# One layer of a vision transformer: patches in six steps, the causal mask added by VectorE, and a new order of the queues

## The chip, the cores and the metric

The kernel runs on one core of a Trainium2 chip. The metric is the device time of one execution in microseconds. The engines are TensorE (PE, weight loads PEld), VectorE (DVE), ScalarE (ACT), GpSimd (POOL) and SyncE (SP, which only issues transfers).

## What is computed

For 128 images of 3 x 224 x 224, float32:

```python
h = layernorm(patches(x) @ W1 + b1) * ln_w + ln_b   # 14 x 14 patches of 16 x 16 x 3, D = 192
h = gelu(h) @ W2 + b2
h = concat([cls_tok, h])                            # 197 tokens
# 12 heads of 16; causal, all float32
score = q @ k.T / 4 + where(causal, -1e9, 0)
h = h + softmax(score) @ v @ wo.T
# feed-forward slot: a mixture of 8 LoRA experts (rank 16, top 2) on qkv, then plain attention
n = layernorm(h)
combine = top2(softmax(n @ Wg.T + bg))
qkv = n @ Wqkv.T + bqkv + 2 * (((n @ A + ba) * combine) @ Bm + combine @ bb)
h = h + softmax(q @ k.T / 4) @ v @ Wproj.T + bproj
```

## The kernel before

Images are worked on in 64 pairs. A pair has four row tiles: two halves (a = 0, 1; 99 and 98 tokens) of two images (b = 0, 1). Each engine has one queue, written out by hand as `body(i)`, in which stages of pairs i-1 to i+3 are mixed; it runs in a loop for pairs 2 to 60 and unrolled at both ends. Engines hand over by counting semaphores (`cnt`), and `held` arguments are the readers that must be done before a PSUM bank is written again.

**Patches.** `load_x` brings an image, channel by channel, into `xb`: partition = channel and row within the patch (48 of them), free = grid row and image column. `copy_x` (VectorE, L1268) copies the right half of each patch's columns to partitions 64 to 111, so that one matmul contracts 48 + 48 values; a row of ones at 48 carries the bias. `patch` (L541) then takes eight steps of 112 rows for each of the four tiles. A float32 matmul runs as two passes, so a block is 16 instructions in the trace.

**Attention.** `s` = 0 is the causal layer, `s` = 1 the second. q and k are cut into three bfloat16 parts (`high`, `remainder`, `cut_mid`, `cut_lo`), and `stack` (SP) copies them into `Qs` and `Ks`. Twelve groups of four heads go through pass 1: `pass1` (L695) writes scores to a slot of two PSUM banks (`z` = 0 or 1), `maximum` (VectorE, L1185) takes the row maximum of the four heads in one TENSOR_REDUCE of up to 788 elements. `max_cut` cuts the negated maximum in three parts, `turn_max` turns them, `copy_mT` (ScalarE) copies them and starts their transfer into `Qs`. `pass2` (L722) computes the scores again, transposed and with the maximum taken off, `exps` (ScalarE) takes the exponential, `zero` (GpSimd) clears what lies after the diagonal for `s` = 0, `av` (L743) multiplies with V. In pass 1 of the causal layer the mask comes from two bfloat16 matmuls ahead of the group (L676):

```python
for k in range(2):
    dst = ps[0:r, 2 * z + k, 0:2 * TOK].rearrange("p (h c) -> p h c", h=2)
    pe.matmul(dst[:, :, a * ROWS[0]:a * ROWS[0] + r], idb_s[0:r, 0:r],
              mask_s[0:r, which, 0:r].unsqueeze(1).to_broadcast([r, 2, r]), start=True, stop=False, ...)
```

**The stage that the prediction walks through.** On TensorE, near the end of `body`: `gate(i1, 1)`, several `pass2(1, i0, ..)` and `av(1, i0, ..)`, `v1(i2, 1)` (L601), then the twelve `pass1(0, i2, u, z)`, mixed with `qk2_start` (L647), `qk2` (L656, L657) and `turn_hw` (L638, L639) of pair i1, `turn_max(0, i2, 0)`, `av(1, i0, 4)` and two patch blocks. On VectorE beside it: `choose1` to `choose3` of pair i1 (L1228 to L1257, the routing, which waits for `gate`), whose result `turn_hw` turns; then `maximum(0, i2, 0..10)`, mixed with three `remainder(1, i1, ..)` (L1178) and `max_cut(0, i2, 0)` (L1193 to L1198). `pass1` u waits in each case for the maximum that last read its slot, `max_done[0]` at least u - 1.

On GpSimd a turn begins with `load_x(i3, 0, 0..2)`, `rsqrt(0, i2, 0)`, `zero` x2, `load_x(i3, 1, 0..2)`. 20 fills at the start (L1376) are VectorE's; `turn_h0`, ScalarE and the first load of channel 2 wait for them or for the row of ones.

Of the kernel before, what the change touches and what calls it, by code (L numbers as in the profile page):

```python
# [32 lines left out]
D = 192  # L33
# [12 lines left out]
SHIFT = 64  # L46
# [58 lines left out]
def vit_tower(nc, x, w1, w2, lnp, wqkv1, wo1, wgl, wqkv2, wlora, wo2, ident, identb, masks, marks, rank8, out):  # L105
    with ExitStack() as ctx:  # L106
# [12 lines left out]
        w1_s = sb("w1_s", [SHIFT + XR, QH, D])  # L119
# [8 lines left out]
        mask_s = sb("mask_s", [HALF + 1, 2, HALF + 1], BF16)  # L128
        rank_s = sb("rank_s", [HALF + 1, EXPERTS])

        xb = sb("xb", [SHIFT + XR, 2, GRID, IMG])
# [51 lines left out]
        bias_row = cnt("bias_row", 0)  # L183
        init_done = cnt("init_done", 0)
        wait_held = cnt("wait_held", 0)
        x_in = [cnt(f"x_in{b}", CHANNELS * 16) for b in range(2)]
# [61 lines left out]
        N_INIT = 20  # L248
# [16 lines left out]
        def _(sp):  # L265
# [59 lines left out]
            def body(i):  # L325
# [4 lines left out]
                if live(i0):  # L330
                    stack(1, i0, 2, 0)
                    stack(1, i0, 1, 2)
                    stack(1, i0, 2, 1)
                    stack(1, i0, 2, 2)
# [5 lines left out]
                if live(i1):  # L340
                    pack_sums(0, i1)
                    pack_heads(0, i1)
                    save_inverse(0, i1)
                if live(i_1):
                    store(i_1)
                if live(i1):
                    spread_sums(0, i1)
                if live(i2):
# [4 lines left out]
                    stack(0, i2, 1, 1)  # L353
                    stack(0, i2, 1, 2)
                    stack(0, i2, 2, 0)
                    stack(0, i2, 2, 1)
                    stack(0, i2, 2, 2)
                if live(i1):
# [3 lines left out]
                    stack(1, i1, 0, 2)  # L362
                    stack(1, i1, 1, 1)

            sp.dma_start(w1_s[:, :, :], w1).then_inc(w1_in.sem, 16)
# [21 lines left out]
        def _(pool):  # L388
            def load_x(n, b, c):
# [4 lines left out]
                if c == 2 and not later(n):  # L394
                    pool.wait_ge(bias_row.sem, 1)
                img = x[bass.ds(pool.snap(2 * n + b), 1)].rearrange("o c (g p) w -> c (o p) g w", p=PATCH)
                pool.dma_start(xb[PATCH * c:PATCH * (c + 1), b, :, :], img[c]).then_inc(x_in[b].sem, 16)  # L397

# [55 lines left out]
            def body(i):  # L454
# [4 lines left out]
                i3 = i + 3  # L459
                if live(i3):  # L460
                    load_x(i3, 0, 0)
                    load_x(i3, 0, 1)
                    load_x(i3, 0, 2)
                if live(i2):
                    rsqrt(0, i2, 0)
                if live(i1):
                    zero(i1, 0, 0)
                    zero(i1, 0, 1)
                if live(i3):
                    load_x(i3, 1, 0)  # L470
                    load_x(i3, 1, 1)
                    load_x(i3, 1, 2)
                if live(i1):
                    zero(i1, 1, 0)
                if live(i2):
                    rsqrt(0, i2, 1)
                if live(i1):
                    zero(i1, 1, 1)
                    zero(i1, 2, 0)
                    zero(i1, 2, 1)  # L480
                if live(i2):
                    rsqrt(1, i2, 0)
                if live(i1):
                    zero(i1, 3, 0)
                    zero(i1, 3, 1)
                    zero(i1, 4, 0)
                    zero(i1, 4, 1)
                    zero(i1, 5, 0)
                    zero(i1, 5, 1)
                if live(i_1):  # L490
                    divide(1, i_1)
                if live(i2):
                    rsqrt(1, i2, 1)
                if live(i0):
                    keep(1, i0)
                if live(i2):
                    cut_mid(0, i2, 0)
                if live(i1):
                    divide(0, i1)
                if live(i2):  # L500
# [5 lines left out]
                if live(i2):  # L506
                    keep(0, i2)
                if live(i1):
# [4 lines left out]
                if live(i1):  # L513
                    cut_mid(1, i1, 0)
                    cut_lo(1, i1, 0)
                    cut_mid(1, i1, 1)
                    cut_lo(1, i1, 1)
                    cut_mid(1, i1, 2)
                    cut_lo(1, i1, 2)

            for i in range(-3, LOOP_FROM):
                body(i)
            with pool.Fori(LOOP_FROM, LOOP_TO) as i:
# [6 lines left out]
        def _(pe):  # L530
# [4 lines left out]
            def patch(n, b, a, *held):  # L535
# [4 lines left out]
                for q in range(QH):  # L540
                    mm = pe.matmul(ps[0:HALF, 6 + b, a * D:(a + 1) * D],  # L541
# [920 lines left out]
```

## Time and profile before

| | |
|---|---|
| median of 3 runs | 4968.14 us (4965.29 to 4977.56) |
| the profiled execution | 4980.65 us, its span 4979.0 us |
| mean granted TensorE clock | 0.977 |
| busy: PE, DVE, ACT, POOL | 93%, 62%, 48%, 38% of the span |
| instructions | 127158 |

The profile is that of one execution. Busy time of an engine counts overlapping instructions once; the mean length of one instruction, given beside it, does not. A row of the timeline is a run of equal instructions: its start in us, the time from the start of the first to the end of the last, the engine, the line of the code, the operation, its operands and how many. The time in which the engine stood idle before it, and who released it, stand in brackets.

### The profile page before, as it was taken

Reading aid. Unit: us, or ns where it says so; the run is one execution under the profiler, and the core shown is the slowest. Engines: PE = TensorE matmul, PEld = TensorE weight load, DVE = VectorE, ACT = ScalarE, POOL = GpSimd, SP = SyncE. Lnnn points to the kernel's source line nnn. Section 1 sums busy time; section 2 is a strip of 40 time slices with the busy share of each in tenths; the row PEclk is TensorE's granted clock in tenths of the full one; section 3 lists DMA queues with packets and bytes.
Section 4 is the critical chain, followed back from the end, with each engine's and each line's share of the span. In section 5 each row is a group of like instructions: output and inputs, shape, how many; then the busy total and the mean of one; then the engine's idle time right before and its main releaser. Section 6 shows DMA issues by size and latency. Waiting matters only on the chain. (4 is left out here: it accounts for less than half of the span.)

```text
span 4979.0 us, 127158 instructions
## 1 busy us (share of the span) xinstructions
PE 4620.7 (93%) x41344; PEld 3756.8 (75%) x41344; DVE 3096.4 (62%) x7253; ACT 2408.9 (48%) x4414; POOL 1868.4 (38%) x2948
## 2 busy tenths in 40 slices
PE   5899999999999999999999999999999999999996
PEld 4677777777777777777777777777777777777774
DVE  4556666666666666666656656656666666666653
ACT  1444544544544544554554555445445455455452
POOL 2333443443433433433433433433333434333331
PEclk8899999999999999999999999999999999999997
DMA  3344444444544544544544544554444444444431
GB/s 65 67 87 89 86 86 88 88 85 87 89 84 86 89 85 86 88 87 84 89 87 85 89 87 84 89 88 80 88 90 81 88 89 84 87 89 86 86 80 41
DMA packets 504371, 419.97 MB, mean 84 GB/s; under 512 B 115646, under 2 KB 485445, under 8 KB 504318
## 3 DMA queue, kind: packets, MB, share of 16 engines
q1 hardware_dynamic: 468798, 337.86, 32.7%
q0 software_dynamic: 24576, 77.09, 12.7%
q10 hardware_dynamic: 10944, 4.33, 0.5%
q8 instruction: 31, 0.51, 0.0%
q14 instruction: 22, 0.18, 0.0%
HBM read 118.61 MB, written 21.80 MB: 28 GB/s over the span
## 5 line engine op out<-in xcount | busy, mean ns | idle before, releaser
L1185 DVE TENSOR_REDUCE mx<-ps 98x4 f32<-98x788 f32 (+2 forms) x1536 | 1288.1, 870 | 579.9 <-PE ps L695 575.8
L990 ACT ACTIVATE P<-ps 99x788 f32<-99x788 f32 (+2 forms) x1536 | 1082.2, 742 | 218.9 <-PE ps L722 195.2
L541 PE MATMUL ps<-w_s,xb 112*98 112x192 f32 x4096 | 774.2, 343 | 34.1 <-DVE xb L1268 33.7
L722 PE MATMUL ps<-Qs,Ks 99*99 99x197 bf16 (+2 forms) x6144 | 665.8, 245 | 134.9 <-DMA Qs<-mT 97.7
L695 PE MATMUL ps<-Ks,Qs 96*98 96x197 bf16 (+2 forms) x6144 | 738.2, 243 | 54.1 <-DVE mx L1185 30.8
L722 PEld LDWEIGHTS ps<-Qs,Ks 99*99 99x99 bf16 (+1 forms) x6144 | 534.5, 127 | 329.5 <-issue 205.9
L413 POOL CAST parts<-rest 128x396 bf16<-128x396 f32 x384 | 197.7, 515 | 1544.4 <-DVE rest L1178 1544.4
L541 PEld LDWEIGHTS ps<-w_s,xb 112*98 112x98 f32 x4096 | 721.7, 258 | 59.5 <-issue 53.3
L695 PEld LDWEIGHTS ps<-Ks,Qs 96*99 96x99 bf16 (+1 forms) x6144 | 550.9, 126 | 132.6 <-DVE mx L1185 80.5
L743 PE MATMUL ps<-P,V 128*32 128x197 f32 x12288 | 614.9, 318 | 37.6 <-POOL P L450 33.9
L980 ACT ACTIVATE O<-ps 128x197 f32<-128x197 f32 x768 | 258.2, 336 | 636.1 <-PE ps L743 626.6
L397 POOL DMA_DIRECT2D xb<-in_x x384 | 244.4, 637 | 763.5 <-PE ps L541 742.7
L955 ACT ACTIVATE parts<-ps 128x396 bf16<-128x396 f32 x384 | 192.1, 500 | 695.1 <-PE ps L657 399.9
L743 PEld LDWEIGHTS ps<-P,V 128*32 128x32 f32 x12288 | 324.9, 110 | 213.4 <-issue 89.5
L450 POOL TENSOR_SCALAR_AFFINE_SELECT P<-P 98x392 f32<-98x392 f32 x768 | 434.8, 582 | 27.9 <-ACT P L990 27.0
L612 PE MATMUL ps<-wo_s,packed 96*99 96x192 f32 (+1 forms) x2048 | 381.3, 334 | 28.6 <-POOL packed L436 18.4
L406 POOL TENSOR_TENSOR rstd<-ve,half_s 99x2 f32<-99x2 f32 x384 | 279.9, 729 | 283.7 <-DVE ve L1157 282.6
L417 POOL TENSOR_TENSOR parts<-rest,parts 128x396 bf16<-128x396 f32 x384 | 362.0, 943 | 25.7
L612 PEld LDWEIGHTS ps<-wo_s,packed 96*99 96x99 f32 (+1 forms) x2048 | 329.0, 168 | 51.1 <-issue 18.8
L592 PE MATMUL ps<-nT,wqkv_s 96*128 96x396 f32 x768 | 298.4, 513 | 1.8 <-ACT nT L947 1.2
L436 POOL TENSOR_TENSOR packed<-packed,spread 96x792 f32<-96x792 f32 x128 | 238.1, 1860 | 154.7 <-issue 86.4
L676 PEld LDWEIGHTS ps<-mask_s,idb_s 99*99 99x99 bf16 (+1 forms) x1536 | 175.9, 127 | 140.4 <-issue 83.7
(99 smaller groups left out, 6539.7 us busy)
## 6 DMA issues: line engine op xcount, KB each, us to landing
Qs<-parts SPq DMA_DIRECT2D x768, 99.0 KB, 3.3
Ks<-parts SPq DMA_DIRECT2D x768, 99.0 KB, 3.5
xb<-in_x POOLq DMA_DIRECT2D x384, 196.0 KB, 7.3
Qs<-parts SPq DMA_DIRECT2D x768, 49.5 KB, 2.7
Ks<-parts SPq DMA_DIRECT2D x768, 49.5 KB, 2.3
packed<-O SPq DMA_DIRECT2D x512, 74.2 KB, 2.7
spread<-inv_dram SPq DMA_DIRECT2D x512, 74.2 KB, 2.3
out<-outb SPq DMA_DIRECT2D x256, 73.5 KB
```

Source lines behind the costliest of these rows:

```text
L406: pool.tensor_tensor(rstd[which][:, 2 * b:2 * b + 2, :], ve[which][:, 2 * b:2 * b + 2, :], half_s[:, 0:2, :], ALU.pow).then_inc(rstd_done[ ...
L417: pool.tensor_tensor(parts[s][:, m, 2, :], rest[:, m, :], parts[s][:, m, 1, :], ALU.subtract).then_inc(lo_done[s].sem, 1)
L450: pool.affine_select(late[:, :, first:first + HALF], late[:, :, first:first + HALF], pattern=[[0, GH], [1, HALF]], compare_op=ALU.is_ge, f ...
L541: mm = pe.matmul(ps[0:HALF, 6 + b, a * D:(a + 1) * D], xb[:, b, 7 * a:7 * a + 7, q:q + PATCH * (GRID - 1) + 1:PATCH], w1_s[:, q, :], start ...
L592: mm = pe.matmul(ps[0:QK, 6 + m % 2, 0:PT], wqkv_s[0][:, c, m * QK:(m + 1) * QK], nT1[:, c, :], start=(c == 0), stop=(c == 1))
L612: mm = pe.matmul(ps[0:TR, 6 + b, a * D:(a + 1) * D], packed[s][0:k, c, image_cols(b, a * TR, (a + 1) * TR)], wo_s[s][0:k, c, :], start=(c ...
L695: mm = pe.matmul(dst, Qs[s][0:SR, hd, tile_cols(2 * b + a)], Ks[s][0:SR, hd, image_cols(b, 0, keys)], start=(s == 1), stop=True, skip_grou ...
L722: mm = pe.matmul(ps[0:r, 2 * z + h // 2, c0 + lo:c0 + TOK], Ks[s][0:SR + PARTS, hd, tile_cols(2 * b + a)], Qs[s][0:SR + PARTS, hd, image_c ...
L743: mm = pe.matmul(ps[32 * h:32 * h + 32, bank, lo:TOK], V[s][:, 2 * b + a, GH * g + h, :], P[:, (2 * v + a) % 4, h * TOK + lo:(h + 1) * TOK ...
L980: nc.scalar.activation(O[s][:, g, image_cols(b)], ps[:, AV_BANK[v], 0:TOK], ACT.Copy).then_inc(av_copied[s].sem, 1)
L990: nc.scalar.activation(dst, score_slot(z, ROWS[a], lo, TOK - lo), ACT.Exp, scale=SCALE).then_inc(exp_done[s].sem, 1)
L1185: dve.tensor_reduce(mx[0:ROWS[a], b, a, GH * g:GH * (g + 1)].rearrange("p (k h) -> p k h", k=2), score_slot(z, ROWS[a], 0, keys), AX_X, AL ...
```

## The change

- Patches: an image is loaded in four parts; the fourth is channel 2 again, eight columns further on, at partitions 48 to 63. `copy_x` makes three copies, to partitions 64 to 127. `patch` takes six steps of 128 rows. The bias comes from a bfloat16 matmul of ones with `b1_s`, which holds b1 cut in three parts at rows 0, 32 and 64.
- `causal` goes. For `s` = 0 `maximum` does, for each head, a TENSOR_TENSOR_REDUCE: scores from PSUM plus the mask (now float32 and of full width) into the new tile `masked`, with the maximum as a second result.
- The order of every queue is new. On TensorE the patch blocks move to `patch(i2, 0, 0)` at the head of the body, `patch(i2, 0, 1)` behind `turn_max(0, i1, 1)`, and `patch(i2, 1, 0)`, `patch(i2, 1, 1)` among `pass2(0, ..)`; `pass2(1, i0, 5, 1)` moves in among the groups of pass 1. On VectorE `copy_x(i3, 0)` moves ahead of `choose1(i1)` and `copy_x(i2, 1)` ahead of `moments(0, i2, 0)`. On GpSimd `cut_lo(1, i0, 2)` and four `zero` come ahead of the first loads, and the eight loads of a turn are spread.
- 16 of the fills move to GpSimd, behind the first loads.

```diff
-                for q in range(QH):
-                    mm = pe.matmul(ps[0:HALF, 6 + b, a * D:(a + 1) * D],
-                                   xb[:, b, 7 * a:7 * a + 7, q:q + PATCH * (GRID - 1) + 1:PATCH],
-                                   w1_s[:, q, :], start=(q == 0), stop=(q == QH - 1))
+                dst = ps[0:HALF, 6 + b, a * D:(a + 1) * D]
+                pe.matmul(dst, ones_b[:, :], b1_s[:, :], start=True, stop=False)
+                for q in range(STEPS):
+                    mm = pe.matmul(dst, xb[:, b, 7 * a:7 * a + 7, q:q + PATCH * (GRID - 1) + 1:PATCH],
+                                   w1_s[:, q, :], start=False, stop=(q == STEPS - 1))
...
+                skip = QH if c == CHANNELS else 0
+                pool.dma_start(xb[PATCH * c:PATCH * (c + 1), b, :, 0:IMG - skip],
+                               img[min(c, 2), :, :, skip:IMG]).then_inc(x_in[b].sem, 16)
...
+                px = xb[:, b, :, :].rearrange("p g (j q) -> p g j q", q=PATCH)
+                dve.tensor_copy(px[64:96, :, :, 0:6], px[0:32, :, :, 6:12])
+                dve.tensor_copy(px[96:128, :, :, 0:4], px[0:32, :, :, 12:16])
+                dve.tensor_copy(px[96:128, :, :, 4:6], px[32:64, :, :, 6:8]).then_inc(x_copied[b].sem, 1)
...
-                if s == 0:
-                    causal(z, a, a)
...
+                r, half = ROWS[a], GH * (u % 2)
+                if u > 1:
+                    dve.wait_ge(max_done[s].sem, max_done[s].at(n, u - 1))
+                elif later(n):
+                    dve.wait_ge(max_done[s].sem, max_done[s].at(n - 1, 11 + u))
+                hold_wait(dve)
+                for h in range(GH):
+                    last = dve.tensor_tensor_reduce(masked[0:r, half + h, 0:keys],
+                                                    ps[0:r, 2 * z + h // 2, (h % 2) * TOK:(h % 2) * TOK + keys],
+                                                    mask_s[0:r, a, 0:keys], 1.0, -BIG, ALU.add, ALU.max,
+                                                    accum_out=mx[0:r, b, a, GH * g + h:GH * g + h + 1])
+                last.then_inc(max_done[s].sem, 1)
```

TensorE's order from the gate on, new (arguments as `pass1(s, n, u, z)`, `pass2(s, n, v, a, z)`):

```python
gate(i1, 0); gate(i1, 1)
pass2(1, i0, 3, 1, 1); av(1, i0, 2); pass2(1, i0, 4, 0, 0); av(1, i0, 3)
pass2(1, i0, 4, 1, 1); pass2(1, i0, 5, 0, 0); v1(i2, 1)
pass1(0, i2, 0, 1); pass1(0, i2, 1, 0); qk2_start(i1, 0); turn_hw(i1)
pass1(0, i2, 2, 1); pass1(0, i2, 3, 0); qk2_start(i1, 1)
pass1(0, i2, 4, 1); qk2(i1, 0); pass1(0, i2, 5, 0); pass2(1, i0, 5, 1, 1); qk2(i1, 1)
pass1(0, i2, 6, 0); qk2_start(i1, 2); pass1(0, i2, 7, 1); qk2(i1, 2)
pass1(0, i2, 8, 0); pass1(0, i2, 9, 1); turn_max(0, i2, 0); pass1(0, i2, 10, 0)
av(1, i0, 4); pass1(0, i2, 11, 1)
# next body: patch(i2, 0, 0); av(1, i_1, 5); pass2(0, i1, 0, 0, 0); pass2(0, i1, 0, 1, 1); turn_max(0, i1, 1); patch(i2, 0, 1)
```

VectorE's order there: `copy_x(i3, 0)`, `choose1` to `choose3` (i1), `maximum(0, i2, 0..5)`, `remainder(1, i1, 0)`, `max_cut(0, i2, 0)`, `maximum` 6 and 7, `remainder` 1, `maximum` 8 and 9, `remainder` 2, `maximum` 10, and 11 in the next body.

GpSimd's order there: `divide(0, i1)`, `load_x(i3, 1, 1)`, the cuts of (0, i2, 0) and (0, i2, 1), `rsqrt(2, i1, 0)`, `keep(0, i2)`, `load_x(i3, 0, 3)`, `rsqrt(2, i1, 1)`, and `load_x(i3, 1, 2)`, `load_x(i3, 1, 3)` among the cuts of (1, i1).

## Rows read from the trace of the kernel before

**Rows 1.** Stretches: from:to, length; busy us of PE, PEld, DVE, ACT, POOL; PEclk; DMA.
```profile
2498.00:2573.00 75.00, 70.87 (x649) 57.81 (x648) 47.90 (x113) 37.80 (x70) 29.45 (x46) 1.00 0.48 87
```

**Rows 2.** Timeline of PE, 2500 to 2580: start, length of the run, instruction, count.
```profile
2501.64 0.85 PE L656 MATMUL ps<-nT,wqkv_s 105*128 105x396 f32 x2
...
2503.00 0.34 PE L676 MATMUL ps<-mask_s,idb_s 98*98 98x196 bf16 x2
...
2518.33 3.04 PE L541 MATMUL ps<-w_s,xb 112*98 112x192 f32 x16
2521.20 0.50 PE L557 MATMUL ps<-id_s,h0n 98*96 98x98 f32 x4
...
2567.80 0.87 PE L743 MATMUL ps<-P,V 128*32 128x197 f32 x16
2568.60 0.88 PE L722 MATMUL ps<-Qs,Ks 99*99 99x197 bf16 x8
...
2570.22 0.93 PE L647 MATMUL ps<-nT,wqkv_s 96*128 96x396 f32 x2
2570.99 0.85 PE L722 MATMUL ps<-Qs,Ks 99*99 99x197 bf16 x8
2571.67 1.47 PE L601 MATMUL ps<-wqkv_s,nT 96*99 96x192 f32 x8
2572.97 0.34 PE L676 MATMUL ps<-mask_s,idb_s 99*99 99x198 bf16 x2
2573.15 0.35 PE L695 MATMUL ps<-Ks,Qs 96*99 96x99 bf16 x4
...
2573.70 0.27 PE L638 MATMUL ps<-id_s,hw 99*128 99x99 f32 x1
...
2574.40 0.34 PE L676 MATMUL ps<-mask_s,idb_s 99*99 99x198 bf16 x2
...
2576.53 0.85 PE L656 MATMUL ps<-nT,wqkv_s 105*128 105x396 f32 x2
```

**Rows 3.** Waits, whole run: us in total, times, longest us.
```profile
PE ps L722 <- DMA Qs<-mT: 97.7, 58, 1.9
```

**Rows 4.** Timeline of DVE, 2500 to 2580.
```profile
2504.61 0.56 DVE L1178 TENSOR_TENSOR rest<-ps,parts 128x396 f32<-128x396 f32 x1
2505.09 0.17 DVE L1193 TENSOR_SCALAR mxp<-mx 99x24 bf16<-99x24 f32 x1
...
2506.02 0.57 DVE L1185 TENSOR_REDUCE mx<-ps 99x4 f32<-99x396 f32 x1
...
2517.56 0.25 DVE L1155 BATCH_NORM_AGGREGATE mv<-st 98x2 f32<-98x6 f32 x2 [0.15 <-DVE st L1151]
...
2539.01 4.59 DVE L1185 TENSOR_REDUCE mx<-ps 99x4 f32<-99x788 f32 x5 [1.75 <-PE ps L695]
...
2568.49 0.19 DVE L1228 TENSOR_REDUCE gm<-gs 99x4 f32<-99x32 f32 x1 [4.41 <-ACT gs L1006]
...
2571.80 0.69 DVE L1257 TENSOR_TENSOR hw<-gs,comb 99x512 f32<-99x512 f32 x1
2573.54 1.05 DVE L1185 TENSOR_REDUCE mx<-ps 99x4 f32<-99x396 f32 x2 [1.04 <-PE ps L695]
```

**Rows 5.** Groups by line and shape: busy us, mean ns of one, idle before.
```profile
L1268 DVE COPY xb<-xb 48x1568 f32<-48x1568 f32 x128 | 132.8, 1038 | 129.6 <-DMA xb<-in_x 129.5
```

**Rows 6.** Timelines of POOL and ACT; last, the image loads of L397.
```profile
2517.56 1.78 POOL L397 DMA_DIRECT2D xb<-in_x  x3 [6.49 <-PE ps L541]
...
2519.58 0.73 ACTq L972 DMA_DIRECT2D Qs<-mT  x1
...
2561.20 0.82 POOL L429 COPY h1k<-h 99x768 f32<-99x768 f32 x1
...
DMA to landing us min/median/max: 4.0/7.3/9.6
```

**Rows 7.** Timeline at the start of the run.
```profile
33.69 11.26 PE L541 MATMUL ps<-w_s,xb 112*98 112x192 f32 x48 [33.69 <-DVE xb L1268]
```

More of the change, by code:

```diff
@@ L45 @@
 XR = CHANNELS * PATCH
-SHIFT = 64
+STEPS = 6
 EXPERTS, RANK = 8, 16
@@ L669, in v2 @@
                 mm.then_inc(v_mm[1].sem, 1)
-            def causal(z, a, which):
-                r = ROWS[a]
-                for k in range(2):
-                    dst = ps[0:r, 2 * z + k, 0:2 * TOK].rearrange("p (h c) -> p h c", h=2)
-                    pe.matmul(dst[:, :, a * ROWS[0]:a * ROWS[0] + r], idb_s[0:r, 0:r],
-                              mask_s[0:r, which, 0:r].unsqueeze(1).to_broadcast([r, 2, r]), start=True, stop=False,
-                              skip_group_check=True)
             def pass1(s, n, u, z, *held):
@@ L771, in body @@
                 if live(i1):
-                    pass2(0, i1, 1, 1, 1, ((exp_done[0], i1, 2),))
+                    pass2(0, i1, 3, 1, 0, ((exp_done[0], i1, 7),))
+                if live(i0):
+                    pass1(1, i0, 1, 1, ((max_done[1], i0, 1),))
                 if live(i2):
@@ L850, in body @@
                 if live(i0):
+                    pass2(1, i0, 2, 0, 0, ((exp_done[1], i0, 3),))
+                    av(1, i0, 0, ((av_copied[0], i1, 5), (av_copied[1], i_1, 5),))
+                    av(1, i0, 1, ((mT_copied[1], i0, 2),))
+                if live(i1):
+                    turn_n2(i1, 1, ((v_copied[1], i0, 2), (added[0], i1, 2),))
+                if live(i0):
                     pass2(1, i0, 2, 1, 1, ((exp_done[1], i0, 4),))
+                    pass2(1, i0, 3, 0, 0, ((exp_done[1], i0, 5),))
@@ L885, in body @@
                 if live(i2):
-                    pass1(0, i2, 5, 1, ((max_done[0], i2, 4),))
+                    pass1(0, i2, 5, 0, ((max_done[0], i2, 4),))
+                if live(i0):
+                    pass2(1, i0, 5, 1, 1, ((max_done[0], i2, 5), (exp_done[1], i0, 10),))
                 if live(i1):
@@ L889, in body @@
                 if live(i2):
-                    pass1(0, i2, 6, 0, ((max_done[0], i2, 5),))
+                    pass1(0, i2, 6, 0, ((max_done[0], i2, 6),))
                 if live(i1):
@@ L1441 @@
         late = np.where(seq[a][None, :] > seq[a][:, None], f(-1e9), f(0))
-        masks[0:r, a, 0:r] = late
+        masks[0:r, a, ROWS[0] * a:ROWS[0] * a + r] = late
     marks = np.ones((2, PT), f)
```

417 lines of the change are left out of this document (215 added, 202 removed).

## The prediction, made before the change was run

> **What bounds the kernel now.** I read the stretch table first: in 75 us from the middle TensorE has work for 70.9 us at a granted clock of 1.00, VectorE for 47.9, ScalarE for 37.8, GpSimd for 29.5 [rows 1]. So TensorE sets the pace, and the clock has nothing to give. The timeline shows the length of a turn of the loop (one pair of images): the same matmul starts at 2501.64 and 2576.53, so 74.89 us [rows 2]. 64 of them are 4793 us, and the other 186 us of the span are fill and drain. Of TensorE's 4 us of idle time in a turn, the list of waits names the largest: 97.7 us over the run for `pass2` behind the transfer that `copy_mT` starts, 58 times [rows 3].
>
> The reader is to keep in mind that a list of instructions shows overlapping lengths. What TensorE pays is the distance from one start to the next, and all prices below are such distances.
>
> **TensorE's work.** A patch block (eight steps, 16 passes) starts at 2518.33 and what follows it at 2521.20: 2.87 us, 0.359 a step [rows 2]. Two steps less save 0.72 on each of four blocks, 2.87 us a pair. The wider contraction, 128 rows in place of 112, I cost at nothing: the two products of `qk2`, one with 128 rows, take 1.36 us for 2 x 396 columns, 1.72 ns a column, and a patch step with 112 rows 1.87 [rows 2]; rows don't set the price. If a step did grow with them (128/112), the 2.87 would be 1.6. The new bias matmul is bf16 with 192 columns. Eight heads of `pass2` with 197 columns take 0.68 us (2570.99 to 2571.67), 0.085 each [rows 2], and four bias matmuls 0.34 us. The two mask matmuls that `causal` puts ahead of a group take 0.18 (2572.97 to 2573.15) [rows 2]; twelve groups are 2.1 us. All of it is back to back on the busy engine:
> -2.87 - 2.1 + 0.34 = -4.6 us a pair, 64 x 4.6 = -295 us.
>
> **VectorE's new maximum.** Now one reduction serves a group of four heads. Two of 396 elements back to back take 1.05 us where one is 0.57 long, so they are 0.48 apart; five of 788 take 4.59, at most 0.92 apart [rows 4]. The slope between the two is 1.1 ns an element at most; with one element in 1.04 ns (412 and 820 ns) 0.07 to 0.1 us of fixed cost an instruction is left; two BATCH_NORM_AGGREGATE of 6 elements in 0.25 us, 0.085 apart, say the same [rows 4]. After the change a group is four instructions of 99 or of 197 elements: 4 x (0.103 + 0.075) = 0.71 and 4 x (0.205 + 0.075) = 1.12 us, if nothing else is added. But each writes two results, the masked scores and the maximum, and no row of before shows such an instruction. The second result costs between nothing and a small instruction that has to wait for the one before: four of those in `max_cut` take 0.93 us (2505.09 to 2506.02), 0.23 each [rows 4]. I take 0.08, what an instruction with next to no elements costs behind another one, because nothing in it must be read back before the next head starts. So a group of 99 columns takes 1.03 and one of 197 takes 1.44, where 0.48 and 0.92 stood: 6.4 us more VectorE work a pair, in one stage.
>
> The Trainium skill, "VectorE: DVE Perf Modes", section "Two Vector instructions with no wait between them", says that an instruction that also writes out its accumulator is two instructions, the main one and an accumulator read. No row here shows it; it speaks for a price like the 0.08 and against nothing at all.
>
> **Does that stage wait for VectorE?** I lay both queues out from the end of `gate(i1, 1)`, t = 0, in the new order. TensorE has `pass2` x4, `av` x2 and `v1` up to the first `pass1(0)`: 4 x 0.34 + 2 x 0.80 + 1.30 = 4.3. Then up to `pass1(0, i2, 11)` it has groups 0 to 10 (0.19 for 99 columns, half of the 0.73 from 2572.97 to 2573.70 less the mask's 0.18; 0.34 for 197; six and five of them: 2.8), `qk2_start` three times 0.77, `turn_hw` 0.70, `qk2` three times 1.36, one `pass2` 0.34, `turn_max` 0.2 (two small bf16 matmuls, like a mask), `av` 0.80: 11.3 [rows 2]. Left alone it arrives at t = 15.6. VectorE: the `av` behind the gate started at 2567.80, `choose1` at 2568.49, and the last step of `choose3` ended at 2572.49, so it is free for the masks at t = 4.7 [rows 2, 4]. `pass1` 11 waits until group 9 is done (`max_done` 10). Up to there VectorE has six groups of 99, four of 197, two `remainder` of 0.48 (2504.61 to 2505.09) and a `max_cut` of 0.93: 6 x 0.71 + 4 x 1.12 + 1.9 = 10.6 without the second result, so t = 15.3, a dead heat. With 0.08 on each of 40 instructions, 3.2 us, it is 18.5, and TensorE stands for 2.9 us a pair, or for all 3.2, since a dead heat isn't free of short waits: I take 3.2, over 62 pairs +198 us. Behind it on TensorE stand `patch(0, 0)` and `av(1, 5)` (3.0 us); they cover groups 10 and 11, so the `pass2` behind them does not wait again. The two patch blocks that stood in this stage before, 5.7 us that gave VectorE time, are gone from it; that is why the stage turns over.
>
> **The copies and the loads.** `copy_x` moves 2352 elements a row in three instructions where it moved 1568 in one of 1.04 us [rows 5]: at that rate 1.6 us, so 0.6 more, twice a pair; if the runs of 6, 4 and 2 words lost the rate (one element a cycle) 2.7. The copy for image 1 lies ahead of `moments`, where VectorE idles for TensorE. The one for image 0 is now put directly ahead of `choose1`, on the path above. It waits for the fourth load, which GpSimd issues behind `keep(0, i2)`. That copy of h1k ends at 2562.0 before, the issue takes 0.6 (three in 1.78), and a load lands 4.0 to 9.6 us after its issue, 7.3 at the median [rows 6]. From 2562.0 on it lands at 2566.0 to 2566.6 at best, is copied by 2568.2, and `choose1` (2568.49) is not late; at the median it is up to 3.0 late. The rows are of three loads in one burst, this one is alone, so I go near the lower end: 0.5 us, +31 us. Ahead of it in GpSimd's queue two more issues of 0.6 us a pair go into 45 us of idle time, and `rsqrt(2, i1, 1)` behind it is late by some 0.4, for which `turn_n2(i1, 1)`, now behind two `av`, has room.
>
> The spread of the loads also takes them out of the way of `copy_mT(0, i1, 1)`. Before, three image loads were issued from 2517.56 on, just ahead of its transfer at 2519.58 [rows 6]. Now GpSimd first zeroes four tiles. But the `pass2` that needs it comes sooner: one patch block and one `av` less stand between. I give back half of 97.7 us: -50 us (bounds nothing and -98). The same places on SP hold the stacks of pass 1 in another order with equal bytes, nothing.
>
> **Start.** The first patch matmul waits until 33.69 us behind 20 fills on VectorE [rows 7]. They move to GpSimd and run beside the patches, but `turn_h0` still waits for them: -10 us, between 0 and -15.
>
> **Sum** against the profiled execution's 4980.65 us: -295 + 198 + 31 - 50 - 10 = -126, so 4855. The median of the runs shown, 4968.14, is 12.5 lower: 4842.
>
> **Rivals.**
> *TensorE stays the bound.* The second result costs nothing: the dead heat above. For it: a TENSOR_REDUCE also ends in a small result and its fixed cost is the common one [rows 4]. The 198 go away: 4842 - 198 = 4644.
> *The mask costs more than it saves.* Each of the 48 instructions is followed by a full wait for its own end, 0.23 us. Stage wait 40 x 0.23 = 9.2 us a pair, 570 in place of 198: 5214, slower. It decides from 324/(40 x 62) = 0.13 us for the second result on. Against it: back to back, instructions that don't read each other's result are closer than they are long [rows 4].
> *VectorE stands in front of `choose1` for the image.* The fourth load lands at the median of the rows: 2.9 us in place of 0.5, +149 us: 4991, about as before. For it: the stacks of pass 1 are on the same 16 DMA engines then. Against it: no burst.
> *The six steps save nothing,* because a step's price is its strided weight load, and that grows: +184, 5026.
>
> **How the numbers follow.** My forecast 0.42, TensorE the bound 0.27, mask too dear 0.13, image late 0.12, steps that save nothing 0.03, and 0.03 for a new wait that I don't see. A measurement of this kernel can tell 0.3%, about 15 us. The forecast's own range is 4740 to 4950 (second result 0.04 to 0.12). The range for 8 in 10 reaches over the first rival and the late image, and cuts most of the dear mask: 4620 to 5010. Faster: 0.42 x 0.95 + 0.27 + 0.12 x 0.3 = 0.71. Same 0.06. Slower 0.23.
>
> **What would show it.** Right: the patch matmuls drop from 64 to 48 a turn with 2.15 us a block, L676 has no rows, a turn takes about 72.9 us, and the largest wait of TensorE is `pass1` behind `mx` in the stage after `v1(i2, 1)`, some 3 us a turn. The new instruction's start-to-start distance decides: 0.26 and 0.36 us for 99 and 197 elements as forecast, 0.18 and 0.28 for the first rival, 0.40 and more for the second. The late image would show as VectorE idle ahead of `copy_x` by DMA xb. Wrong would also be a wait of `pass2` behind mT that has grown, since its time to land must fall by more than the work in front of it shrank.

## The result and the profile after

The changed kernel takes 4994.34 us (median of 7 runs, 4988.31 to 5006.34), the kernel before on the same chip 4968.7: a ratio of 1.0049 (95% interval 1.0039 to 1.0058). It is slower by 0.5%, where I had forecast 4842. The page of its profiled execution (span 4991.9 us, mean granted clock 0.951 against 0.977), engines first, then the transfer queues with packets, MB and share of 16 engines' time:

```profile
PE 4446.0 (89%) x39040; PEld 3563.2 (71%) x39040; DVE 3360.9 (67%) x12878; ACT 2399.5 (48%) x4414; POOL 1924.8 (39%) x3092
...
q1 hardware_dynamic: 468816, 337.76, 47.8%
q0 software_dynamic: 32768, 101.88, 12.2%
```

Before, PE was busy for 4620.7 us and q1 (stacks, mT, packed) took 32.7% for the same bytes; q0, the image loads, had 24576 packets and 77.09 MB. So TensorE is busy for 174.7 us less and idle for 187.6 us more: the span grows by 12.9. The list of waits says where TensorE now stands (columns as in [rows 3]):

```profile
PE ps L711 <- DMA Ks<-parts: 149.3, 61, 17.4
PE ps L639 <- POOL packed L442: 125.7, 64, 13.4
PE ps L711 <- issue: 67.1, 64, 14.2
PE ps L711 <- DVE mx L1206: 36.1, 69, 1.5
...
PE ps L737 <- DMA Qs<-mT: 25.2, 57, 1.7
```

The last one answers to [rows 3]. Before, the first was 11.9 (once, at the start), the second 18.4 (13.4 of it in one wait), and `issue` ahead of pass 1 13.0. L711 is `pass1`, L639 `project`. TensorE's timeline answers to [rows 2]: the start of the stage that the prediction walks through, two patch blocks, and the three stands.

```profile
2512.62 0.54 PE L711 MATMUL ps<-Ks,Qs 96*98 96x197 bf16 x4
2513.04 0.28 PE L567 MATMUL ps<-b_s,ones_b 65*98 65x192 bf16 x1
2513.16 2.28 PE L569 MATMUL ps<-w_s,xb 128*98 128x192 f32 x12
2515.37 0.87 PE L758 MATMUL ps<-P,V 128*32 128x197 f32 x16
...
2528.45 0.54 PE L711 MATMUL ps<-Ks,Qs 96*99 96x197 bf16 x4 [2.14 <-DMA Ks<-parts]
2528.83 0.25 PE L567 MATMUL ps<-b_s,ones_b 65*98 65x192 bf16 x1
2528.91 3.57 PE L569 MATMUL ps<-w_s,xb 128*98 128x192 f32 x12
2532.27 0.54 PE L737 MATMUL ps<-Qs,Ks 99*98 99x98 bf16 x4
...
2547.78 1.52 PE L639 MATMUL ps<-wo_s,packed 96*99 96x192 f32 x8 [1.78 <-POOL packed L442]
...
2575.01 0.55 PE L711 MATMUL ps<-Ks,Qs 96*99 96x99 bf16 x8 [0.63 <-issue]
```

The same matmul started at 2500.08, so this turn is 74.93 us long, as long as before. A patch block takes 2.33 us (2513.04 to 2515.37) where it took 2.87; but the one behind the 2.14 us stand takes 3.4. Stretches show why (from:to, length, busy of PE, PEld, DVE, ACT, POOL, granted clock, DMA share, GB/s); they answer to [rows 1]:

```profile
2525.00:2528.00 3.00, 1.31 (x20) 0.94 (x12) 0.00 (x0) 2.98 (x5) 1.71 (x5) 1.00 1.18 126
2529.00:2532.00 3.00, 3.00 (x13) 2.78 (x13) 0.98 (x1) 1.35 (x2) 0.00 (x0) 0.60 0.67 75
...
2533.00:2536.00 3.00, 3.00 (x39) 2.48 (x41) 2.78 (x9) 1.40 (x4) 1.78 (x3) 1.00 0.28 67
...
2500.08:2575.01 74.93, 68.25 (x610) 54.55 (x611) 52.68 (x201) 37.50 (x69) 29.89 (x48) 0.98 0.68 92
```

While TensorE stands, the DMA share is above 1. Behind the stand the granted clock is 0.60 over 3 us (mostly the lower level, 1.2 GHz), and then 1.00 again: this stand is paid twice. Not every stand is: in the 3 us behind the one of 1.78 us for `packed`, and behind the 1.50 us ahead of 2500.08, the clock is 1.00.

VectorE's new instruction, all of the run, by shape (us, mean ns of one | idle before), and its timeline; they answer to [rows 4]:

```profile
L1206 DVE CUSTOM_DVE_ANT_0 masked<-ps,mask_s 98x197 f32<-98x197 f32 x1536 | 454.1, 357 | 21.9 <-PE ps L711 21.8
...
L1206 DVE CUSTOM_DVE_ANT_0 masked<-ps,mask_s 99x99 f32<-99x99 f32 x1536 | 298.3, 256 | 128.1 <-PE ps L711 121.7
L1206 DVE DVE_READ_ACCUMULATOR2_ANT mx<- 99x1 f32 x1536 | 125.0, 81 | 0.0
```

```profile
2575.60 0.26 DVE L1206 CUSTOM_DVE_ANT_0 masked<-ps,mask_s 99x99 f32<-99x99 f32 x1 [1.29 <-PE ps L711]
2575.78 0.08 DVE L1206 DVE_READ_ACCUMULATOR2_ANT mx<- 99x1 f32 x1
2575.78 0.25 DVE L1206 CUSTOM_DVE_ANT_0 masked<-ps,mask_s 99x99 f32<-99x99 f32 x1
2575.97 0.08 DVE L1206 DVE_READ_ACCUMULATOR2_ANT mx<- 99x1 f32 x1
...
2578.69 0.35 DVE L1206 CUSTOM_DVE_ANT_0 masked<-ps,mask_s 98x197 f32<-98x197 f32 x1
2578.97 0.08 DVE L1206 DVE_READ_ACCUMULATOR2_ANT mx<- 98x1 f32 x1
2578.97 0.35 DVE L1206 CUSTOM_DVE_ANT_0 masked<-ps,mask_s 98x197 f32<-98x197 f32 x1
```

Heads start 0.18 and 0.28 us apart. That is the first rival's price; the read of the second result has a row of 81 ns, but the next head starts beside it.

The loads on VectorE's side, in the same turn: the first of the three copies for image 0, with its wait for the fourth load, and `choose1` behind it.

```profile
2567.12 0.77 DVE L1291 COPY xb<-xb 32x1176 f32<-32x1176 f32 x1 [1.52 <-DMA xb<-in_x]
...
2570.31 0.19 DVE L1252 TENSOR_REDUCE gm<-gs 99x4 f32<-99x32 f32 x1 [1.48 <-ACT gs L1020]
```

### The profile page after: what moved, and what is told of

The parts are those of the page before. It is cut to its first block and busy times, and to the rows that moved or that the text cites. A ratio compares the mean times of both kernels' runs of the same rounds, so it can differ in the third digit from the quotient of the medians.

```text
span 4991.9 us, 129444 instructions
## 1 busy us (share of the span) xinstructions
PE 4446.0 (89%) x39040; PEld 3563.2 (71%) x39040; DVE 3360.9 (67%) x12878; ACT 2399.5 (48%) x4414; POOL 1924.8 (39%) x3092
## 3 DMA queue, kind: packets, MB, share of 16 engines
q1 hardware_dynamic: 468816, 337.76, 47.8%
## 5 line engine op out<-in xcount | busy, mean ns | idle before, releaser
L711 PE MATMUL ps<-Ks,Qs 96*98 96x197 bf16 (+2 forms) x6144 | 747.3, 256 | 287.9 <-DMA Ks<-parts 149.3
L1196 DVE TENSOR_REDUCE mx<-ps 99x4 f32<-99x788 f32 (+1 forms) x768 | 719.9, 967 | 403.1 <-PE ps L711 401.6
L711 PEld LDWEIGHTS ps<-Ks,Qs 96*99 96x99 bf16 (+1 forms) x6144 | 576.5, 134 | 526.2 <-issue 287.8
L1206 DVE CUSTOM_DVE_ANT_0 masked<-ps,mask_s 99x99 f32<-99x99 f32 (+1 forms) x3072 | 743.0, 306 | 150.0 <-PE ps L711 143.5
L737 PE MATMUL ps<-Qs,Ks 99*99 99x197 bf16 (+2 forms) x6144 | 673.0, 244 | 38.5 <-DMA Qs<-mT 25.2
L569 PE MATMUL ps<-w_s,xb 128*98 128x192 f32 x3072 | 625.2, 357 | 0.0
L569 PEld LDWEIGHTS ps<-w_s,xb 128*98 128x98 f32 x3072 | 573.4, 259 | 8.1
L639 PE MATMUL ps<-wo_s,packed 96*99 96x192 f32 (+1 forms) x2048 | 434.8, 361 | 126.9 <-POOL packed L442 125.7
L639 PEld LDWEIGHTS ps<-wo_s,packed 96*99 96x99 f32 (+1 forms) x2048 | 353.2, 185 | 151.5 <-issue 134.4
L403 POOL DMA_DIRECT2D xb<-in_x x512 | 301.6, 589 | 332.0 <-PE ps L569 315.4
L1180 DVE TENSOR_SCALAR n<-h,mv,rstd 99x192 f32<-99x192 f32 x512 | 347.5, 718 | 60.4 <-POOL rstd L412 59.2
L975 ACT ACTIVATE V<-ps 99x384 f32<-99x384 f32 x256 | 125.5, 490 | 460.8 <-PE ps L628 240.5
## 6 DMA issues: line engine op xcount, KB each, us to landing
Qs<-parts SPq DMA_DIRECT2D x768, 49.5 KB, 4.1
Ks<-parts SPq DMA_DIRECT2D x768, 49.5 KB, 4.2
```

The source lines that it names most:

```text
L403: pool.dma_start(xb[PATCH * c:PATCH * (c + 1), b, :, 0:IMG - skip], img[min(c, 2), :, :, skip:IMG]).then_inc(x_in[b].sem, 16)
L569: mm = pe.matmul(dst, xb[:, b, 7 * a:7 * a + 7, q:q + PATCH * (GRID - 1) + 1:PATCH], w1_s[:, q, :], start=False, stop=(q == STEPS - 1))
L639: mm = pe.matmul(ps[0:TR, 6 + b, a * D:(a + 1) * D], packed[s][0:k, c, image_cols(b, a * TR, (a + 1) * TR)], wo_s[s][0:k, c, :], start=(c ...
L711: mm = pe.matmul(dst, Qs[s][0:SR, hd, tile_cols(2 * b + a)], Ks[s][0:SR, hd, image_cols(b, 0, keys)], start=True, stop=True)
L737: mm = pe.matmul(ps[0:r, 2 * z + h // 2, c0 + lo:c0 + TOK], Ks[s][0:SR + PARTS, hd, tile_cols(2 * b + a)], Qs[s][0:SR + PARTS, hd, image_c ...
L1180: last = dve.tensor_scalar(dst[:, t, :], src, mv[which][0:r, t, 0:1], rstd[which][0:r, t, :], ALU.subtract, ALU.mult)
```

## The experiments

**The late places, one at a time.** Theory: work taken off TensorE in front of a transfer only makes TensorE early. First the chain to `packed`, on GpSimd:

```diff
-                if live(i2):
-                    rsqrt(1, i2, 1)
                 if live(i_1):
                     divide(1, i_1)
+                if live(i2):
+                    rsqrt(1, i2, 1)
```

> Changed kernel with one swap in GpSimd's order: divide(1, i-1) ahead of rsqrt(1, i+2, 1). Theory A (TensorE's wait of 2.0 us a turn at project(1) for `packed` comes from the division standing behind an rsqrt that waits for VectorE): the wait of L639 for packed goes from 126 us to under 30, and the time falls by 80 to 130 us. Rival (the chain before it, from invert over the DRAM round trip, is the late one): spread lands only just ahead, the wait falls by less than 30 us and so does the time.

5019.1 us, ratio 1.0110 (1.0081 to 1.0139). The wait for `packed` fell from 125.7 to 37.8, but `project` then stood 50.2 for `rest` and `pass1` 94.9 in `issue`. The wait only moved, and the kernel lost 25 us where 80 to 130 were to be won.

Next the kernel after, its own order kept, with small image loads:

> Changed kernel in which every image load inside the loop brings only the first of 14 grid rows (the output is that of stale pixels): issue, semaphores and order stay, the image bytes go. Theory B (the stacks of layer 2 land late because the image loads, now spread over the turn, share the DMA engines with them): Ks lands in 2.5 to 3 us in place of 4.2, TensorE's wait for it at pass1(1, 0) falls from 149 us to under 70, the granted clock rises to 0.97, and the time falls by 100 to 200 us. Rival C (the 24 transfers are bound by SyncE's issue, 0.6 us each, and TensorE merely comes too early): the wait stays above 100 us and the time falls by less than 50 us.

```diff
+                rows = GRID if isinstance(n, int) else 1
-                pool.dma_start(xb[PATCH * c:PATCH * (c + 1), b, :, 0:IMG - skip],
-                               img[min(c, 2), :, :, skip:IMG]).then_inc(x_in[b].sem, 16)
+                pool.dma_start(xb[PATCH * c:PATCH * (c + 1), b, 0:rows, 0:IMG - skip],
+                               img[min(c, 2), :, 0:rows, skip:IMG]).then_inc(x_in[b].sem, 16)
```

4867.7, ratio 0.9798 (0.9781 to 0.9814): 127 us less, without one matmul less. The stacks of four heads (49.5 KB, those of both layers) land after 2.8 us for q and 2.3 for k where the kernel after has 4.1 and 4.2, and q1's share is 31.7%. Theory B has the time right and the rest not: the wait of pass 1 for layer 2's stacks is still 109.4 and the clock 0.954. That part is rival C's, whose time is wrong.

**Pass 1 of layer 2 later.** `pass1(1, i0, 0)` goes behind `patch(i2, 1, 1)` and `pass2(0, i1, 3, 1)`, `pass1(1, i0, 1)` behind `second(i2, 0)`, and the maxima follow on VectorE:

```diff
-                    pass1(1, i0, 0, 1, ((exp_done[0], i1, 6), (exp_done[1], i_1, 12),))
                 if live(i2):
                     patch(i2, 1, 1)
...
                     pass2(0, i1, 3, 1, 0, ((exp_done[0], i1, 7),))
+                    pass1(1, i0, 0, 1, ((exp_done[0], i1, 6), (exp_done[1], i_1, 12),))
```

> Changed kernel with pass1(1, 0) behind patch(1, 1) and pass2(0, 3, 1), and pass1(1, 1) behind second(0); VectorE takes moments(0, 1) ahead of maximum(1, 0). Theory C (TensorE comes to pass1(1, 0) 2.3 us too early, and the stand costs the clock of the stretch behind it): wait for Ks from 149 us to under 30, granted clock from 0.951 to 0.97 or more, time 150 to 220 us shorter. Rival (the wait only moves: to mx, to the next group or to packed): less than 60 us.

4855.2, ratio 0.9771 (0.9755 to 0.9787), clock 0.964: the wait for the stacks is 16.8 (16.3 of it at the start). 132 us less of it give 139, a little less than theory C had. With `divide` first as well:

> Changed kernel with both reorderings, divide first and pass1 later. If both waits are on TensorE's path: the two gains add, 230 to 330 us, 4670 to 4760 us, faster than both kernels. If another chain of the turn holds the pace (VectorE's maxima of layer 2, or the stacks), the sum is well short of that.

4843.7, ratio 0.9750 (0.9734 to 0.9767), clock 0.971: 11 us more than the later pass 1 alone gives, so the two gains do not add. `packed` falls from 125.5 to 48.2, but `project` now waits 47.1 for `rest`, and `issue` ahead of pass 1 grows from 71.8 to 90.4.

**Which part does what, in the order of before.** The parts put into the old kernel, the four loads of an image as one burst where three stood:

> Kernel before, its order of every queue kept, with the mask part alone: causal() gone, VectorE adds the mask a head at a time. Theory D (the parts are worth what they take off TensorE, and the new order threw it away by coming too early to the stacks): the old order has some 6 us between the last stack's landing and pass1(1, 0), so the 2.1 us a turn come through: 100 to 140 us faster. Rival E (VectorE's 2.7 us a turn more hold TensorE back in the pass 1 stage): gain below 50 us, with L695 waiting for mx 60 us or more.

4984.2, 1.0024 (1.0015 to 1.0034). PE's busy time falls by 107 us and nothing of it comes through: the wait of `pass2` for `mx` grows from 23.8 to 71.0, and the one for mT stays (99.8). Rival E, then.

> Kernel before with its order, and the patch part alone: six steps, bias matmul, three copies, the fourth load behind the third of each image in one burst of four. Theory D: 2.87 - 0.34 = 2.5 us a turn, 140 to 180 us faster. Rival F (the 25 MB more on the DMA engines and the longer copies hold the mT transfer or the patches back): gain below 80 us, with the wait of pass2 for mT up from 98 us to over 150.

5162.5, 1.0376 (1.0352 to 1.0400): slower by far more than rival F had. The wait of `pass2` for mT is 182.1, TensorE waits 64.9 for `h0n` (9.3 before) and 78.9 for `mx` in pass 1 (30.8 before), VectorE waits 327.2 for the image (129.5 before), and at a clock of 0.940 PE is busy for 4657.2 us, longer than with eight steps. The stacks land as fast as before (2.7 and 2.3 us for four heads).

> Kernel before with its order and both parts. Theory D: the gains nearly add, 4.6 us a turn less the mT wait that comes sooner: 220 to 290 us faster, 4680 to 4750 us, and faster than x4_both. Rival G (4.6 us a turn less bring TensorE to the stacks too early in any order, and the DMA chain sets the turn): no more than 150 us, with a wait for Ks of 100 us or more.

5099.4, 1.0264 (1.0247 to 1.0281). Its waits, `pass2` first:

```profile
PE ps L720 <- DMA Qs<-mT: 150.0, 63, 3.5
PE ps L694 <- DVE mx L1184: 81.5, 71, 2.1
PE ps L720 <- DVE mx L1184: 73.5, 49, 8.3
```

The burst of four loads takes GpSimd 2.40 us from 2574.52 on, and the mT transfer of 2576.54 is issued behind it. This is neither theory D, which had 4680 to 4750, nor rival G, whose wait for Ks is 13.3 us, all at the start.

**Loads out of the way of the stacks.** The best order so far, with the eight loads behind SP's 24 stack transfers:

> x4_both with the eight image loads put where no stacks are in flight: three behind zero(3, 0), three behind rsqrt(1, i+2, 0) and zero(5, 1), two behind divide(1). Theory B (loads among the stacks make these land in 4.4 us in place of 2.3 to 3.5): Ks lands in 3.5 us or less, the wait of pass1 that shows as issue (90 us, its stacks of layer 1) goes, 40 to 90 us faster than x4_both. Rival: the loads now delay packed, spread and mT, and the time stays within 30 us or grows.

```diff
-                if live(i3):
-                    load_x(i3, 0, 0)
-                    load_x(i3, 0, 1)
                 if live(i1):
                     zero(i1, 2, 0)
...
                 if live(i3):
-                    load_x(i3, 0, 2)
+                    load_x(i3, 0, 3)
+                    load_x(i3, 1, 0)
+                    load_x(i3, 1, 1)
                 if live(i_1):
                     divide(1, i_1)
```

5055.6, 1.0164 (1.0142 to 1.0186). The stacks did land sooner (those of k after 3.4 us for eight heads and 2.3 for four, from 4.5 and 4.4), but the loads now lay ahead of the way to `packed`: that wait grew from 48.2 to 281.8.

**The same cut in the new order.** The kernel after with the mask undone, with the patches undone, with both undone, and the old order with both parts and small loads:

> The kernel after with the mask undone: the two mask matmuls ahead of a group of pass 1 and the plain maximum are back, the six patch steps, the fourth load and the new order stay. Theory A (work taken off TensorE in this order comes back as waits for the stacks, packed and a lower clock, so the mask's 2.1 us a pair bought almost nothing): 4970 to 5030, about as after, with the stack wait of pass 1 still 2.0 us or more (it lies behind three patch blocks and no mask). Rival (the new maximum itself costs time in the first stage of a turn): 4900 or less. Second rival (the mask was worth its full 130 us and the rest ate it): 5100 or more.

4991.3, 1.0041 (1.0025 to 1.0057). The time is theory A's, the mechanism is not: the waits for stacks are 36.0 and 15.6, and `pass2` waits 121.3 for mT where the kernel after has 25.2. Why the mT wait comes back with the mask matmuls no run shows. Beside six steps in this order the mask is worth nothing.

> The kernel after with both undone: the new order of all queues with the work of before on every engine. If the order itself costs nothing or gives something: 4930 to 4975, with the wait of pass2 for mT at 25 or so in place of 98 us and the stack wait gone. If the new order is worse than the old one for the same work, and this is what loses: 5020 or more. Theory A expects about 4960 (4935 to 4985).

4924.6, 0.9914 (0.9898 to 0.9931). Its stack wait is 13.0, all at the start, and the one for mT 1.6. The wait for `packed`, 124.9, is there already. The new order by itself wins 46 us against the kernel before beside it (4970.5).

> The kernel after with the patches undone: eight steps, three loads an image, one copy; the mask on VectorE and the new order stay. Three patch blocks, 2.2 us, come back between the first stack of layer 2 and pass1(1, 0), and the loads move a quarter fewer packets. Theory A (the stack wait of 2.14 us is the patches' saving come back): the stack wait drops to 0.5 us or less, and the time is 4930 to 4990, so the patches' saving of 184 us on TensorE was worth nothing or less. Rival (the six steps do save, the mask loses): 5100 or more.

5163.2, 1.0399 (1.0377 to 1.0420), and this was not the mask. The instruction queue of the page, and VectorE's timeline between the last head of `maximum(0, i2, 10)` and the first of group 11:

```profile
q14 instruction: 317, 2.60, 0.3%
```

```profile
2592.86 0.36 DVE L1196 CUSTOM_DVE_ANT_0 masked<-ps,mask_s 98x197 f32<-98x197 f32 x1
...
2596.38 0.36 DVE L1196 CUSTOM_DVE_ANT_0 masked<-ps,mask_s 98x197 f32<-98x197 f32 x1 [3.16 <-issue]
```

and TensorE's behind it:

```profile
2599.87 0.34 PE L711 MATMUL ps<-idb_s,mxp 99*36 99x99 bf16 x2 [1.83 <-DVE mxp L1212]
2600.14 5.44 PE L558 MATMUL ps<-w_s,xb 112*98 112x192 f32 x16
```

In every other kernel that queue has 22 to 28 packets, 0.2 MB. `maximum(0, i2, 10)` is the last thing in the body of VectorE's loop and group 11 the first, so the stand lies at the loop's branch, and not within a group. It comes 58 times, 180.4 us in all, and a loop over pairs 2 to 60 branches back 58 times. TensorE stands for it, and the patch block behind takes 5.4 us in place of 2.9. The same kernel with 40 one-element memsets ahead of VectorE's loop:

> The mask on VectorE in the new order with eight patch steps, as measured at 5163, with 40 one-element memsets more on VectorE ahead of its loop and nothing else. In the run at 5163 the queue of instruction loads moved 317 packets, 2.60 MB, where every other kernel has 22 to 28 packets, 0.2 MB, and VectorE stood 3.16 us a turn between two heads of one group, releaser issue. Theory A: the loop of VectorE's program lay so that a part of it was fetched again in every turn, an effect of where the code lies and not of the mask. Then the shift gives about 25 packets, no such stand, and 4830 to 4900. Rival (the mask's stage is too dear with three patch blocks beside it, whatever the code): 5000 or more.

```diff
             dve.memset(xb[SHIFT // 2:SHIFT, :, :, :], 1.0).then_inc(bias_row.sem, 1)
+            for k in range(40):
+                dve.memset(pad_s[:, k:k + 1], 0.0)
```

The old order with small loads, first with both parts:

> The six steps and VectorE's mask in the order of before (5099), with image loads in the loop that bring one of 14 grid rows (the outputs come from old pixels). Theory A (the bursts' traffic is what makes mT, xb and the stacks late in that order): 4830 to 4900, mT wait below 60 us. Rival (the queue places, the issue of four loads and the three copies on VectorE cost it, not the bytes): above 5000, mT wait still over 120 us.

4733.7, 0.9530 (0.9514 to 0.9546): 365 us less than with whole loads, and faster than theory A had; PE's busy time is 4357.4, the mT wait 8.7. Then the kernel before:

> The kernel before with image loads that bring one of 14 grid rows in the loop (the outputs come from old pixels). It is the base for the run at 4734, the six steps and the mask in the same order with such loads. Theory A (the bursts cost the kernel before only its wait of pass2 for mT, 1.6 us a turn, and the same bursts with a fourth load cost the changed one 365 us): 4865 to 4920, the mT wait below 20 us. Then the work taken off TensorE is worth 130 to 190 where no load is in the way. Rival (the kernel before is slowed by its loads as much as the changed one): 4750 or less, and the change is worth nothing even then.

4832.2, 0.9718 (0.9699 to 0.9736). So where no load is in the way both parts give 98 us. The matmuls taken out are 230 us of busy time (4587.8 to 4357.4); 133 come back as idle time even then. The time lies between the theory's and the rival's.

**The fourth load alone.** As in the run with small loads, but for c = 3 only:

> The kernel after, in which the fourth load of an image, the one that the six steps need, brings one of 14 grid rows (the outputs come from old pixels); the other three are whole. Measured: all four whole 4994, all four small 4868. Theory A (each of the four loads has a like share, the three were there before): 4950 to 4975. Rival (it is the fourth load that does the harm, in its own places of the queue): 4865 to 4900. Second rival (its bytes are harmless, its place in the queue and the issue count): 4985 or more.

4888.2, 0.9846 (0.9826 to 0.9865): the rival. 106 of the 127 us are the fourth load's. The stacks' wait mostly stays:

```profile
PE ps L712 <- DMA Ks<-parts: 127.0, 61, 16.6
PE ps L640 <- POOL packed L443: 125.4, 64, 13.5
PE ps L712 <- issue: 47.8, 64, 14.3
```

What goes with the bytes is spread over many places: 22 us of the wait for stacks, 23 for mT, 19 of `issue`, 19 of `av` waiting for P, and 29 of PE's busy time. And 4888.2 with six steps is still 47 us above the 4840.8 with eight, so the bytes of the fourth load are not all that the six steps cost.

**The parts in the better order.**

> The best kernel so far (4844: the changed kernel with pass 1 of layer 2 later and divide before rsqrt) with the mask undone. Theory A (where TensorE does not arrive early at anything, work off it counts in full): 4844 + 2.1 x 62 = 4975, between 4940 and 4980. Rival (the mask gives nothing in this order either, its stage waits for VectorE): 4830 to 4870.

4970.4, 0.9983 (0.9961 to 1.0005), ten runs from 4937 to 4988. The number is theory A's, its reason only in part: PE is busy for 93 us more, and `pass2` waits 126.7 for mT where the kernel at 4844 has 17.6.

> The order of the best kernel so far with the work of before on every engine: eight steps, three loads, mask matmuls. Theory A (the order has no wait left that this work would hide but the one for packed): 4880 to 4930, so that both parts together are worth 40 to 90 us in it and not 295. Rival (the better order only serves the lighter TensorE): 4960 or more.

4895.4, 0.9845 (0.9826 to 0.9863).

> The order of the best kernel with six steps (4844), with eight patch steps and three loads an image in it, the mask on VectorE, and 40 one-element memsets ahead of VectorE's loop. Sum from the measured ones: 4895 (this order, eight steps, no mask) less what the mask gave in the new order (4925 to 4841, 84): 4811, between 4780 and 4840, and faster than any so far. Rival (the mask gives nothing where the wait for packed is gone): 4880 or more. If VectorE's loop is fetched again (its instruction queue over 300 packets), 5100.

4838.8, 0.9738 (0.9724 to 0.9751), clock 0.981, which the runs do not tell apart from 4841 and 4844. Medians in us, side by side:

| order | neither part | six steps | mask on VectorE | both |
|---|---|---|---|---|
| of before | 4969 | 5162 | 4984 | 5099 |
| new | 4925 | 4991 | 4841 | 4994 |
| new, pass 1 of layer 2 later, `divide` first | 4895 | 4970 | 4839 | 4844 |

Beside eight steps the mask costs 15 us in the first row and gives 84 and 57 in the lower two; beside six steps it gives 63, nothing and 127. The six steps never gain: they cost 193, 67 and 75 without the mask, and 115, 153 and 5 with it, the 5 within the spread of the runs. They take as much work from TensorE as the mask does (four blocks at 0.54 us, twelve groups at 0.18, about 2.2 us a pair each). What one part is worth depends on the other and on the order.

## Why the prediction was wrong

It failed in the sum's premise that what is taken off the busiest engine counts in full. The forecast's terms can be put beside the runs along one path (order first, then the mask, then the six steps; another path divides the sum otherwise). Us:

| | forecast | measured |
|---|---|---|
| new order and start | -50 - 10 | -44 |
| mask on VectorE | -134 + 198 | -84 |
| six steps, their load and copies | -162 + 31 | +153 |

The miss is in the last line: the six steps were to give 131 us and cost 153. The mask was to cost 64 and gives 84, which hid a part of it.

**TensorE's work, -295.** The right kind, too large. A block costs 2.33 us with its bias matmul, where the sum had 2.24 (2.15 + 0.085): the bias matmul stands 0.12 ahead of the first pass in this block (0.08 in two others), and 12 passes take 2.21, 0.368 a step. The width of the contraction costs next to nothing, as said. With small loads in the order of before the same cut is 230 us of PE's busy time. The mask's share of it is 107 (4984), not 134. In the kernel after the whole cut is 174.7: the same 39040 matmuls take 4357.4 us at a mean clock of 0.983 and 4446.0 at 0.951. I put the 89 us down to the clock, which in the turn shown is low behind the 2.14 us stand; no run changes the clock alone.

**Does that stage wait, +198.** Wrong. The second result costs no distance (0.18 and 0.28 us a head), so the layout's "dead heat" held: pass1(0, .., 0) to 11 takes 12.5 us (2500.08 to 2512.62), 0.5 of it a wait for `mx`, so TensorE's own part is 12.0 and not 11.3, and the wait for `mx` is 36.1 us over the run where 30.8 stood for the old maximum. The Trainium skill, "VectorE: DVE Perf Modes", section "Two Vector instructions with no wait between them", calls such an instruction two, the main one and an accumulator read. The rows of 81 ns agree; the distance does not grow by them, and I had taken the two as one price.

**The copies and the loads, +31 - 50.** This is the step that failed. It asked when the fourth load lands, and not what it does to others; and it put "the stacks in another order with equal bytes" at nothing without asking when TensorE comes to them. The copy for image 0 did wait for its load (1.52 us in the turn shown, 224.9 for both images over the run where 129.5 stood), but it was in time: `choose1` starts at 2570.31, 1.48 us later than VectorE could, for ScalarE. The mT wait fell by 72.5, more than the 50. What the step left out is this:

First, the bytes. 25 MB more, the fourth load, cost 106 us (4994 to 4888 when only its bytes go). The share of q1's packets rises for equal bytes: 32.7% before, 38.4 in the new order with three loads, 39.2 with the fourth one small, 47.8 in the kernel after. DMA issues of the kernel after, KB each and median us to landing, for the stacks of four heads, both layers:

```profile
Qs<-parts SPq DMA_DIRECT2D x768, 49.5 KB, 4.1
Ks<-parts SPq DMA_DIRECT2D x768, 49.5 KB, 4.2
```

Before, they took 2.7 and 2.3. The Trainium skill, "DMA: Bandwidth & Descriptors", section "Queues, rings and completion order", has each DMA engine take packets from its queues in turn; the longer landings agree with that, though no run here shows the turns themselves.

Second, the place of `pass1(1, i0, 0)`, which waits for the last stack of layer 2. SP's last issues of k for layer 2, what the last two took to land, and in the kernel before the `pass1` that waits for them; before, then after:

```profile
2517.40 2.58 SPq L280 DMA_DIRECT2D Ks<-parts  x4
DMA to landing us min/median/max: 8.6/8.6/8.7
2531.30 0.50 PE L695 MATMUL ps<-Ks,Qs 96*99 96x197 bf16 x4
```

```profile
2521.60 1.26 SPq L287 DMA_DIRECT2D Ks<-parts  x2
DMA to landing us min/median/max: 4.9/5.4/5.9
```

Before, the last stack is issued at 2519.4 and lands near 2528.1, and TensorE comes 3.2 us later. After, it is issued at 2522.3 and lands near 2528.2, and TensorE has come at 2526.3. Counted from `pass1(0, .., 0)` of the same turn (2498.26 before, 2500.08 after), the last stack lands sooner than before (28.1 us in place of 29.8), and TensorE comes 6.8 us sooner (26.2 in place of 33.0). So most of this wait is TensorE's early arrival, from the new order and from the work taken off, and not a later landing. The runs agree: of 149.3 us over the run, 127.0 stay with the fourth load small and 109.4 with all of them small; it is 14.3 with eight steps in the same order, and 16.8 with pass 1 moved.

**The wait that I didn't see, 0.03.** It held most. Stacks +137, `packed` +107, `issue` ahead of pass 1 +54: 299 us of new waits, against 187.6 of new idle time in all, since others shrank. The one for `packed` comes with the order alone. Moving pass 1 of layer 2 behind work that was there anyway gave 139 back, more than its 132 of waiting; PE's busy time fell by 25 us with it, at a clock of 0.964. The `issue` wait of pass 1, 0.63 and 1.50 us in the turns shown, is most likely for the last stack of layer 1: issued at 2495.7 and 2571.2, it takes 4.3 and 3.8 us to land, and `pass1` starts at 2500.08 and 2575.01. No run changed it alone.

**Start, -10.** The first patch starts at 22.9 in place of 33.69 [rows 7], but TensorE then stood 12.1 us for a weight (`wo_s`), and the next step starts only 2.5 us sooner.

**Rivals.** "TensorE stays the bound" had the right price of the new instruction and the wrong time, since it kept the rest of the turn as it was. "VectorE stands for the image" gave 4991 and is close by accident: VectorE does idle ahead of `copy_x`, which was its sign, but `choose1` is not late for it. "The mask costs more than it saves" and "the six steps save nothing because the step grows" were wrong as mechanisms (0.368 us a step for 0.359). The six steps did save nothing: their fourth load costs 106 us, and with its bytes gone they still cost 47.

## What to carry to other kernels

Before you count work taken off the busiest engine, list the transfers that end just ahead of it and their slack (here 3.2 us at layer 2's stacks), and count a new order's earlier arrivals against the same slack. Beyond it the saving turns into a stand, which can cost a second time at the lower clock. An edit that trades matmuls for bytes has its price in other transfers' landing times, so price it by those too, and not only by when its own load arrives. Time the parts and the order apart, and together: here the order and the mask were good (4841), the third part ate both, and in another order it cost next to nothing (4844).

## What was not expected of the hardware

- A TENSOR_TENSOR_REDUCE with a second result, 99 or 197 elements from PSUM, starts 0.18 or 0.28 us behind the one before; the read of its accumulator (81 ns) runs beside the next.
- Forty small instructions ahead of VectorE's loop decided whether code was fetched in each turn: without them 317 instruction packets, 2.60 MB, and a stand of about 3.1 us at the loop's branch, 58 times; with them 27 packets, 0.22 MB, and no such stand; 5163 against 4841 us. The Trainium skill, "Runtime: NRT & Kernel Launch", section "Instruction fetch mechanics", says that a taken branch to code outside a small window makes a fetch that execution waits for; the place of the stand agrees, but the loop ends in the same branch in both kernels, so where the code lies makes the difference; how, no run shows.
- Behind a stand of 2.14 us the granted clock was 0.60 over 3 us, and a patch block of 2.33 us took 3.4; in the run at 5163 it was 0.50 over 6 us behind a stand of 1.83, and a block of 2.9 took 5.4. Behind stands of 1.78 and 1.50 us in the kernel after and 1.70 in the kernel before it was 1.00 over 3 us.
- The whole loads of images, 77 MB in 5 ms, cost the kernel before 140 us (4972 to 4832). TensorE's wait for an image is the same 33.7 us at the start in both; what goes is the wait for mT, from 97.7 [rows 3] to 4.5, and 33 us of its busy time.
